# Graph network kernel: a partition's four node rows placed side by side in memory

### What does this kernel compute?

```python
# first network: a message per edge, averaged per target node
h = concatenate([x[col], edge_attr], axis=1)
h = relu(h @ W1a + b1a) @ W1b + b1b
sums = segment_sum(h, row); cnt = segment_sum(ones, row)
agg = sums / maximum(cnt, 1.0)[:, None]
x = layernorm(x + relu(concatenate([x, agg], axis=1) @ W2a + b2a) @ W2b + b2b)

# second network: three graph convolutions
norm = dinv[src] * dinv[dst]
h = relu(x @ lin0_w + lin0_b)
for l in range(3):
    hw = h @ conv_w[l]
    agg = segment_sum(hw[src] * norm[:, None], dst) + conv_b[l]
    h = relu((agg - bn_mean[l]) * rsqrt(bn_var[l] + eps) * bn_gamma[l] + bn_beta[l])
x = layernorm(x + h @ lin1_w + lin1_b)
```

### Which lines change?

A chunk's node with number 4p + q now sits on partition p in quarter q, so the four rows of one partition are consecutive in memory. Every transfer between node rows in memory and a tile of node rows uses the new layout: the store of `p_table`, the loads of the four `sums` tables and of x, the stores and loads of `x1_rows`, the stores of `g_tables` and `t_tables`, and the store of the output. Tiles that hold nodes as columns are read or written with a step of four columns where the two orders meet: the product with x in `setup` and in `update_nodes`, the scaling by `dinv`, the writing of `acc`, and the reading of the scaled sums by the rectifier in `convolve`. The memory contents of the tables are as before.

```diff
-  sp.dma_start(p_table[c * CHUNK:(c + 1) * CHUNK, :].rearrange("(q p) n -> p q n", p=P),
+  sp.dma_start(p_table[c * CHUNK:(c + 1) * CHUNK, :].rearrange("(p q) n -> p q n", p=P),
                pr[:, c % DEEP, :, :]).then_inc(stored[c % DEEP], 16)
...
-  last = nc.tensor.matmul(ps[b][:, q, :], xc[:, b, q * P:(q + 1) * P], w1x[:, :], start=True, stop=True)
+  last = nc.tensor.matmul(ps[b][:, q, :], xc[:, b, q::QUARTERS], w1x[:, :], start=True, stop=True)
...
+def by_quarter(columns):
+    return columns.rearrange("f (p q) -> f q p", q=QUARTERS)
...
-  sp.dma_start(part[:, b, j, :, :], sums[j][at, :].rearrange("(q p) n -> p q n", p=P)).then_inc(part_in[b], 16)
+  sp.dma_start(part[:, b, j, :, :], sums[j][at, :].rearrange("(p q) n -> p q n", p=P)).then_inc(part_in[b], 16)
...
-  sp.dma_start(x_rows[:, b, :, :], ins["x"][at, :].rearrange("(q p) n -> p q n", p=P)).then_inc(x_in[b], 16)
+  sp.dma_start(x_rows[:, b, :, :], ins["x"][at, :].rearrange("(p q) n -> p q n", p=P)).then_inc(x_in[b], 16)
...
-  nc.vector.tensor_tensor(hs_c[:, :], h_c[:, :], dinv[:, c % 4, :], ALU.mult).then_inc(hs_ready, 1)
+  nc.vector.tensor_tensor(hs_c[:, :].rearrange("f (q p) -> f q p", p=P), h_c[:, :].rearrange("f (q p) -> f q p", p=P),
+                          by_quarter(dinv[:, c % 4, :]), ALU.mult).then_inc(hs_ready, 1)
...
-  nc.tensor.matmul(flat(pb), t["w2x"][:, :], x_cols[:, b, :], start=True, stop=False)
+  nc.tensor.matmul(pb[:, :, :], t["w2x"][:, :], by_quarter(x_cols[:, b, :]), start=True, stop=False)
...
-  nc.scalar.activation(acc[:, bass.ds(c * CHUNK, CHUNK)], flat(pd), ACT.Copy).then_inc(acc_ready, 1)
+  nc.scalar.activation(by_quarter(acc[:, bass.ds(c * CHUNK, CHUNK)]), pd[:, :, :], ACT.Copy).then_inc(acc_ready, 1)
...
-  nc.vector.tensor_scalar(acc[:, nodes_of(j)], pc[:, :], 0.0, None, ALU.add).then_inc(acc_ready, 1)
+  nc.vector.tensor_scalar(by_quarter(acc[:, nodes_of(j)]), pc[:, :].rearrange("f (q p) -> f q p", p=P), 0.0, None, ALU.add).then_inc(acc_ready, 1)
...
-  nc.scalar.activation(h_c[:, :], t_c[:, :], ACT.Relu, bias=t["bn_b"][:, layer:layer + 1],
+  nc.scalar.activation(h_c[:, :].rearrange("f (q p) -> f q p", p=P), by_quarter(t_c[:, :]), ACT.Relu, bias=t["bn_b"][:, layer:layer + 1],
                        scale=t["bn_s"][:, layer:layer + 1]).then_inc(h_ready, 1)
```

More of the change, by code:

```diff
@@ L1132, in step @@
                     act.wait_ge(x1_ready, c * QUARTERS + QUARTERS + 1)
-                    act.dma_start(x1_rows[bass.ds(c * CHUNK, CHUNK), :].rearrange("(q p) n -> p q n", p=P),
+                    act.dma_start(x1_rows[bass.ds(c * CHUNK, CHUNK), :].rearrange("(p q) n -> p q n", p=P),
                                   x1[:, b, :, :]).then_inc(x1_stored[b], 16)
@@ L1137, in step @@
                     act.wait_ge(g_ready, c + 2)
-                    act.dma_start(g_table[bass.ds(c * CHUNK, CHUNK), :].rearrange("(q p) n -> p q n", p=P),
+                    act.dma_start(g_table[bass.ds(c * CHUNK, CHUNK), :].rearrange("(p q) n -> p q n", p=P),
                                   g_rows[:, b, :, :]).then_inc(g_stored[b], 16)
@@ L1144, in step @@
                     act.wait_ge(split, c * 3 + 3)
-                    act.dma_start(t_table[bass.ds(c * CHUNK, CHUNK), :].rearrange("(q p) n -> p q n", p=P),
+                    act.dma_start(t_table[bass.ds(c * CHUNK, CHUNK), :].rearrange("(p q) n -> p q n", p=P),
                                   pieces[:, b, :, :, :].rearrange("p q a n -> p q (a n)")).then_inc(t_stored[b], 16)
@@ L1340, in scale_back @@
                 dve.wait_ge(projected, j + 1)
-                nc.vector.tensor_tensor(hs_c[:, :], h_c[:, :], dinv[:, j % 2, :], ALU.mult).then_inc(hs_ready, 1)
+                nc.vector.tensor_tensor(hs_c[:, :].rearrange("f (q p) -> f q p", p=P), h_c[:, :].rearrange("f (q p) -> f q p", p=P),
+                                        by_quarter(dinv[:, j % 2, :]), ALU.mult).then_inc(hs_ready, 1)
             def conclude(layer, j):
@@ L1502, in load_x1 @@
                 if i < NCHUNK:
-                    act.dma_start(x1[:, i % 2, :, :], x1_rows[nodes_of(i), :].rearrange("(q p) n -> p q n", p=P)).then_inc(x1_in[i % 2], 16)
+                    act.dma_start(x1[:, i % 2, :, :], x1_rows[nodes_of(i), :].rearrange("(p q) n -> p q n", p=P)).then_inc(x1_in[i % 2], 16)
             def rectify(layer, j):
@@ L1522, in store @@
                 nc.scalar.activation(pieces[:, :, 0, :], g_rows[:, :, :], ACT.Copy).then_inc(first_piece, 1)
-                act.dma_start(g_tables[(layer + 1) % 2][nodes_of(j), :].rearrange("(q p) n -> p q n", p=P), g_rows[:, :, :]).then_inc(g_stored, 16)
+                act.dma_start(g_tables[(layer + 1) % 2][nodes_of(j), :].rearrange("(p q) n -> p q n", p=P), g_rows[:, :, :]).then_inc(g_stored, 16)
                 act.wait_ge(split, j * 3 + 3)
-                act.dma_start(t_tables[(layer + 1) % 2][nodes_of(j), :].rearrange("(q p) n -> p q n", p=P),
+                act.dma_start(t_tables[(layer + 1) % 2][nodes_of(j), :].rearrange("(p q) n -> p q n", p=P),
                               pieces[:, :, :, :].rearrange("p q a n -> p q (a n)")).then_inc(t_stored, 16)
@@ L1539, in normalize @@
                 act.wait_ge(y_ready, i * QUARTERS + QUARTERS + 1)
-                act.dma_start(out[nodes_of(j), :].rearrange("(q p) n -> p q n", p=P), y[:, :, :]).then_inc(stored, 16)
+                act.dma_start(out[nodes_of(j), :].rearrange("(p q) n -> p q n", p=P), y[:, :, :]).then_inc(stored, 16)
             act.sem_inc(g_stored, 16)
```

### Where does the old version spend its time?

One profiled execution on the slowest core, in us unless ns is written; L12 is line 12 of the kernel. 1 busy time (PEld: TensorE's weight loads), 2 busy tenths in 40 slices (PEclk: granted clock), 3 DMA queues, 4 the chain that ended last, 5 costly groups with the idle time before them and its releaser, 6 DMA issues. The chain is left out here.

```text
span 6231.1 us, 92177 instructions
## 1 busy us (share of the span) xinstructions
PE 4909.3 (79%) x27196; PEld 3356.0 (54%) x27196; DVE 3568.4 (57%) x11840; ACT 1262.2 (20%) x2610; POOL 4663.2 (75%) x3770
## 2 busy tenths in 40 slices
PE   3777777777777777777747799998799998799997
PEld 2555555555555555555534455555455555455555
DVE  4877778777777777877748433334333334333334
ACT  0222223333333333333325100001000001000002
POOL 2888888888888888888864477777577777677776
PEclk7989999989898999989979899999899999999998
DMA  8566666666666677776769656556565655555664
GB/s 311 96 113 113 113 111 132 127 123 126 131 133 136 131 145 136 136 143 132 135 141 281 213 198 208 200 199 207 178 204 197 205 199 192 190 200 195 202 203 145
DMA packets 758307, 1039.98 MB, mean 167 GB/s; under 512 B 113696, under 2 KB 641057, under 8 KB 736366
## 3 DMA queue, kind: packets, MB, share of 16 engines
q1 hardware_dynamic: 269508, 571.03, 28.4%
q0 software_dynamic: 296896, 265.75, 26.8%
q10 hardware_dynamic: 191466, 197.79, 9.5%
HBM read 731.49 MB, written 302.73 MB: 166 GB/s over the span
## 5 line engine op out<-in xcount | busy, mean ns | idle before, releaser
L854 POOL DMA_INDIRECT sums<-total,target x1568 | 2521.6, 1608 | 529.2 <-issue 355.6
L1289 POOL DMA_INDIRECT c_rows<-g_table,src_all x2064 | 1996.7, 967 | 753.8 <-issue 670.1
L1440 PE MATMUL c_dense<-c_a_part,c_t_part 128*128 128x512 bf16 x7056 | 1558.4, 380 | 54.2 <-issue 27.8
L747 PE MATMUL ps_a<-key_at,low_at 128*128 128x448 bf16 x3962 | 864.3, 365 | 614.9 <-ACT a_out L804 342.2
L1440 PEld LDWEIGHTS c_dense<-c_a_part,c_t_part 128*128 128x128 bf16 x7056 | 693.4, 98 | 875.8 <-issue 78.9
L747 PEld LDWEIGHTS ps_a<-key_at,low_at 128*128 128x128 bf16 x3962 | 373.8, 104 | 1051.2 <-issue 448.6
L1429 PE MATMUL c_ps<-c_pick,c_rows 128*128 128x192 f32 x4128 | 787.1, 350 | 185.4 <-DMA c_rows<-g_table,src_all 185.3
L1429 PEld LDWEIGHTS c_ps<-c_pick,c_rows 128*128 128x128 f32 x4128 | 751.1, 207 | 238.0 <-DMA c_rows<-g_table,src_all 203.5
L716 PE MATMUL ps_rows<-mixed_w,mixed 128*128 128x128 f32 x3136 | 661.5, 295 | 186.1 <-DVE pick L635 186.0
L676 DVE TENSOR_SCALAR key_at<-iota_k,key_all 128x784 bf16<-128x784 f16 x1981 | 745.7, 433 | 0.2 <-issue 0.2
L1326 DVE TENSOR_TENSOR acc<-acc,c_dense 128x512 f32<-128x512 f32 x168 | 115.5, 688 | 1052.9 <-PE c_dense L1440 1052.9
(11 more groups left out here) (177 smaller groups left out, 3723.2 us busy)
## 6 DMA issues: line engine op xcount, KB each, us to landing
c_a_part<-a_matrix SPq DMA_DIRECT2D x168, 1792.0 KB
index_b<-index SPq DMA_DIRECT2D x196, 512.0 KB
a_matrix<-a_out ACTq DMA_DIRECT2D x64, 1568.0 KB, 6.3
mixed<-in_attrT SPq DMA_DIRECT2D x196, 256.0 KB
c_rows<-g_table,src_all POOLq DMA_INDIRECT x2064
c_t_part<-t_table SPq DMA_DIRECT2D x21, 1344.0 KB
part<-sums SPq DMA_DIRECT2D x100, 258.0 KB, 6.2
sums<-total,target POOLq DMA_INDIRECT x1568
```

Of the source, the lines that this page charges most:

```text
L747: last = nc.tensor.matmul(ps_a[g][:, :, :].rearrange("p a w -> p (a w)"), low_at[:, j % 2, q, :], key_at[:, j % 2, q, bank[0] * plan.part: ...
L854: pool.indirect_dma_start(sums[k], bass.IndirectOffsetOnAxis(ap=target[:, b, q:q + 1], axis=0), total[:, b, q, :], None, compute_op=ALU.ad ...
L1289: pool.indirect_dma_start(rows[:, m % RING, q, :], None, g_tables[layer % 2], bass.IndirectOffsetOnAxis(ap=src_all[:, at], axis=0)).then_i ...
L1440: last = nc.tensor.matmul(ps_d[U % 2][:, :].rearrange("f (k d) -> f k d", d=NODES_A), t_part[:, G % 2, h, piece * FEATURES:(piece + 1) * F ...
```

### How long did it take before?

| what | before |
|---|---|
| median of three runs | 6249.48 us |
| time of the profiled execution | 6233.14 us |
| its span | 6231.1 us |
| PE, DVE, ACT, POOL busy | 79%, 57%, 20%, 75% |
| DMA packets | 758307, of which 641057 under 2 KB |
| bytes moved | 1039.98 MB |
| setup, from the start to about | 160 us |
| node update, from about 3230 us to | 3490 us |
| the three layers of convolution | from there to the end |

### What happened to the run time?

Change in run time: +0.83%.

The change makes the kernel slower by 0.8%: a median of 6302.4 us (four runs, 6295.38 to 6315.51) against 6250.41 us (four runs, 6248.52 to 6258.41), a ratio of 1.0083 with a 95% interval from 1.0064 to 1.0102.

A forecast was written before the change was run, and what follows sets the result against it. The prediction took the DMA engines to bound setup and the node update, and GpSimd's indirect fetches to pace the convolutions. It summed 6249 - 17 (node update) - 6 (setup) - 1 (layer ends) = 6225 us, range 6200 to 6246.

The forecast's parts named there:

- The DMA engines bound the node update: Node update: DMA engines are busy all the time, so larger packets shorten the stage; 17 us counted as gain.
- The forecast that transfer time would go away: Node update, 3240 to 3480 us: at setup's rate 61.2 MB need 164 us, not 218, so about 54 us goes.
- VectorE's work stays, so the stage can lose 29 us at most: Node update: VectorE is busy 44.5 of 50 us, so the stage of about 265 us loses at most 29 us.
- Access with a step of four columns is nearly free in 32-bit data: Stepped access on VectorE, ScalarE and TensorE: expected to be nearly free in 32-bit data, no time counted for it.
- a gain of 1 us at their ends: Ends of the layers, where the last store of g_table is waited for: perhaps 1 us gained.
- Setup was forecast to gain 6 us: Setup: p_table stored as 3,200 packets instead of 12,800 of 512 bytes, 90 us less over 16 engines, or 6 us.
- The strongest way to the other side: Stepped accesses cost 1 us per chunk each in node update and layer ends, DMA gain lost: 6265 us; slower given 0.07.

### Why was the prediction wrong?

**The main cause.** The kernel lost 52 us, and two causes of about the same size show in its stages: GpSimd's additions moved beside VectorE operations on which every chunk waits (29.9 us, all in the node update), and accesses with a step of four columns (13.6 us in the node update, about 16 us in the first two layers). Setup gained about 4 us against them. With the ten transfers changed and every access left plain, the whole kernel took 1.0042 times the time before; with the accesses changed and the old transfers, 1.0051 times.

**How faster transfers cost 29.9 us.** With them alone the node update took 318.5 us in place of 288.6. The partial sums of a chunk land sooner, GpSimd adds them sooner, and its additions now run beside VectorE's `hs_c` (the scaling by `dinv`), `left` and `pieces` (the splitting of a row into three bf16 pieces), through which the chain of every chunk passes. An operation that meets an addition takes up to 1.1 us more. Three edits show it. Changing the load of the sums alone made the stage 323.2 us. Putting that load alone back into rows made it 299.8 us in the changed kernel. And making GpSimd wait until VectorE is past those operations took it from 333.1 to 299.2 us with all transfers and accesses of the change in place, while the same wait in the kernel before left its time where it was (ratio 1.0000, 0.9987 to 1.0012). Part of the 29.9 us may be TensorE's clock: from 3320 to 3380 us the granted clock was 1.00 before and 0.91 with the transfers alone, and the mean of a `po` product went from 279 to 318 ns. The clock was back at 1.00 when GpSimd was made to wait, so it fell only together with the collisions; its own share was not measured.

**"The DMA engines bound the node update": the step that failed first.** They were full (a share of 1.00) and GpSimd waited 80 us for the sums. But the chain went from one `res` of VectorE (a chunk's rows ahead of their layer norm) to the next, and over the whole stage before, VectorE waited only 11.8 us for GpSimd's sums, 10.6 of it once at the start. With GpSimd's additions kept off the chain, the stage took 299.2 us with the new transfers and 302.2 us with the old ones, so the transfers themselves were worth about 3 us there, where 17 were counted. A full resource and a long wait of an engine that is off the chain are no bound. The forecast that transfer time would go away was right in kind: from 3240 to 3480 us the DMA engines' share fell from 91% to 67%. But fewer bytes moved in that window after (55.06 MB against 61.22), and at the same bytes the 218 us of transfer time fell to about 178, a gain of 40 us and not of 54.

**"VectorE's work stays, so the stage can lose 29 us at most".** The count of its instructions stays, but their durations depended on what GpSimd did beside them. `left`, which the change does not touch, went from a mean of 680 to 1206 ns, and `some_d` (a diagonal matrix that the next products need, off the chain) from 1507 to 812 ns. The 1507 ns stood in the profile before, at more than twice the shortest of the same operation (682 ns), and were the sign that GpSimd and VectorE meet there. The forecast took busy time as work, and expected -17 us where the transfers gave +29.9.

**"Access with a step of four columns is nearly free in 32-bit data".** It was not. ScalarE's rectifier, with a stepped input, went from 813 to 1299 ns, its stepped write of `acc` from 577 to 1080, VectorE's scaling by `dinv` in the layers from 687 to 1075, its stepped write of `acc` from 684 to 1090, and TensorE's product with stepped `x_cols` from 611 to 1070 ns. With these accesses alone and the old transfers, the node update took 13.6 us more. In the layers the rectifier and the scaling stand one behind the other in the chain of waits. In the kernel after, at the end of layer 1:

```profile
4449.92 1.30 ACT c_h_c L1518
...
4451.24 1.07 DVE c_hs_c L1347
...
4452.35 2.08 PE c_pr L1199 x8
4454.43 1.72 PE c_pc L1200 x2
```

The same two links took 0.82 and 0.70 us before, so each chunk on that chain pays 0.85 us. Layers 1 and 2 together took 1834 to 1846 us in the four kernels with plain accesses and 1854 to 1862 us in the four with stepped ones, 16 us more by the means. The forecast had the layers unchanged but for a gain of 1 us at their ends. Layer 3 differs by 1.3 us by the means.

**Setup and the layers' ends.** Setup was forecast to gain 6 us. Message passing began at 143.4 to 145.9 us in the four kernels that store `p_table` in 2 KB pieces and at 147.0 to 151.8 us in the four that store it in rows: 4.4 us by the means. This term was right, somewhat too large. The last stores of `g_table` in the first two layers landed in 3.14 and 2.89 us before and in 3.00 and 3.09 us after; of the 1 us forecast there, nothing is seen.

**The strongest way to the other side** was put at 6265 us, by stepped accesses slowing the node update and the ends of the layers. That mechanism is there, with about 13.6 and 16 us, though each access cost 0.4 to 0.5 us and not 1 us, and it is about half of the loss. That the DMA engines' gain would not be passed on also came true, but for another reason. The collision of GpSimd with VectorE, which turned that gain into a loss, was not thought of at all, and the time came out at 6302.4 us.

The Trainium skill, in SBUF — State Buffer, section "Who interferes with whom", says that a VectorE instruction with two SBUF inputs contends with a GpSimd instruction that reads SBUF, and that the one that comes first holds the port to its end. The trace agrees where it can be read: `left` has two SBUF inputs and ended 0.55 us after the addition beside it, and `res`, one of whose inputs lies in PSUM, ran beside an addition in 15 of the 25 chunks before and took no more than 0.69 us in any. By that section the price of a collision is the rest of the other's instruction; here it was up to 1.1 us. The first of the two `pieces` has one input and was drawn out as well, from 427 to up to 1502 ns, so two inputs were not needed for it.

### What carries over to other kernels?

A faster transfer is also an earlier start of whatever waits for it. Before shortening a load, ask which engine begins then, and beside which operations of which other engine; an operation whose mean is far above its shortest duration marks such a meeting, and whether it lies on the chain decides what it costs. Here one added wait gave 34 us of the node update back, and the same wait in the kernel before gained nothing. And count a changed layout at both ends: what the DMA engines save in packets, the other engines pay for in stepped accesses, which were 1.6 to 1.9 times as long here.

### What did the runs show of the hardware?

- A step of four 32-bit columns (16 bytes) in SBUF costs, for 128x512 elements, about 0.39 us on a VectorE read, 0.41 us on a VectorE write, 0.49 us on a ScalarE read and 0.50 us on a ScalarE write, and 0.46 us on each of the two TensorE passes over a moving operand. The Trainium skill, in SBUF — State Buffer, under the section "Door 1: The DMA port swizzle (why `[64,N]` ≈ `[32,N]`)", tells of 16-byte lines in SBUF, where each access that crosses to a new line pays a penalty. That agrees with these five, in which every element lies in a new line. The same note puts the step that is free for fp32 at four elements; here a step of four was not free, and the measurement decides.
- A VectorE operation beside a GpSimd addition took up to 1.1 us more (`left` 0.68 to 1.78 us, `hs_c` 1.06 to 2.18 us). The additions themselves, a minimum of 1.26 us, were drawn out to as much as 2.14 us. VectorE's `res`, with one input in PSUM, was not drawn out by them.
- Larger packets were cheaper by their bytes: queue 1 took 38 ns for a mean of 630 bytes before, and after it 90 ns for 1829 bytes (47.3% of 16 engines over 240 us, by 20188 packets).
